# A decoder layer on one core: the first pair of batches prepared in another order

**Profiler page.** One profiled execution on the slowest core, in us unless ns is written; L12 is line 12 of the kernel. 1 busy time (PEld: TensorE's weight loads), 2 busy tenths in 40 slices (PEclk: granted clock), 3 DMA queues, 4 the chain that ended last, 5 costly groups with the idle time before them and its releaser, 6 DMA issues.

```text
span 765.1 us, 19319 instructions
## 1 busy us (share of the span) xinstructions
PE 726.2 (95%) x7812; PEld 546.4 (71%) x7812; DVE 587.3 (77%) x1223; ACT 551.3 (72%) x1124; POOL 41.7 (5%) x79
## 2 busy tenths in 40 slices
PE   7978999999999999999999999999999999997897
PEld 4844687767776777687768776877677777645596
DVE  4346889797979797979797979797979796328853
ACT  4424888888888888888888888888888879405231
POOL 3000000000000000000000000000000000022300
PEclk8556999999999999999999999999999999999999
DMA  7100062000000000000000000000000000000000
GB/s 164 69 2 31 1 175 78 32 2 31 2 32 2 31 2 32 2 32 2 31 3 32 2 32 1 32 2 32 1 2 2 2 2 2 27 5 1 1 2 25
DMA packets 9051, 18.39 MB, mean 24 GB/s; under 512 B 987, under 2 KB 4579, under 8 KB 8868
## 3 DMA queue, kind: packets, MB, share of 16 engines
q1 hardware_dynamic: 8036, 17.00, 7.2%
q10 hardware_dynamic: 928, 0.15, 0.2%
HBM read 16.24 MB, written 0.46 MB: 22 GB/s over the span
## 4 chain that ended last, share of the span: by engine, by line
PE 58%; DVE 19%; ACT 17%; issue 5%; POOL 0%; DVEq 0%; ACTq 0%
DVE mx L1271 8%; PE bank L661 7%; PE bank L662 6%; PE bank L663 5%; PE bank L639 5%; PE bank L680 5%; DVE plo L1285 5%; PE bank L682 4%; PE bank L681 4%; ACT phi L1088 4%; ACT prob L1086 4%; PE bank L838 3%; ACT cT L1000 2%; PE bank L591 2%; ACT kb L1043 2%
## 5 line engine op out<-in xcount | busy, mean ns | idle before, releaser
L1285 DVE TENSOR_TENSOR plo<-prob,phi 125x512 f16<-125x512 f32 (+1 forms) x384 | 236.1, 618 | 61.0 <-ACT phi L1088 58.5
L1086 ACT ACTIVATE prob<-bank 125x512 f32<-125x512 f32 (+1 forms) x384 | 210.4, 548 | 75.8 <-PE bank L663 72.7
L1271 DVE TENSOR_REDUCE mx<-bank 128x1 f32<-128x500 f32 x336 | 216.2, 671 | 3.5 <-PE bank L639 3.5
L1088 ACT ACTIVATE phi<-bank 125x512 f16<-125x512 f32 (+1 forms) x384 | 210.3, 548 | 0.0
L680 PE MATMUL bank<-cs,phi 125*128 125x97 f16 x1344 | 205.7, 207 | 0.5 <-DVE plo L1285 0.5
L682 PE MATMUL bank<-cs,plo 125*128 125x97 f16 x1344 | 204.9, 206 | 0.0
L681 PE MATMUL bank<-cs,phi 125*128 125x96 f16 x1344 | 204.3, 206 | 0.0
L681 PEld LDWEIGHTS bank<-cs,phi 125*128 125x128 f16 x1344 | 130.8, 97 | 31.7 <-issue 0.3
L680 PEld LDWEIGHTS bank<-cs,phi 125*128 125x128 f16 x1344 | 130.1, 97 | 27.7 <-DVE plo L1285 9.5
L661 PE MATMUL bank<-qhi,cT 97*125 97x512 f16 (+1 forms) x384 | 141.0, 367 | 1.0 <-ACT phi L1088 0.6
L639 PE MATMUL bank<-cT,qhi 96*128 96x500 f16 x336 | 130.2, 389 | 12.0 <-DVE mx L1271 10.5
(11 more groups left out here) (233 smaller groups left out, 902.4 us busy)
## 6 DMA issues: line engine op xcount, KB each, us to landing
cf<-in_ctx SPq DMA_DIRECT2D x16, 562.5 KB
fc<-in_L_ffn_fc2s SPq DMA_DIRECT2D x1, 2048.0 KB, 18.8
wkv<-in_L_xattn_Wkv SPq DMA_DIRECT2D x1, 768.0 KB, 8.8
wq<-in_L_xattn_Wq SPq DMA_DIRECT2D x1, 512.0 KB, 4.6
wproj<-in_L_xattn_Wproj SPq DMA_DIRECT2D x1, 512.0 KB, 11.2
x1p<-x SPq DMA_DIRECT2D x2, 224.0 KB
out<-res SPq DMA_DIRECT2D x2, 224.0 KB, 2.7
xin<-in_x SPq DMA_DIRECT2D x1, 224.0 KB
```

Source lines behind the costliest of these rows:

```text
L1086: act.activation(prob[i % 3][:, 0:HW[g]], src, ACT.Exp).then_inc(prob_ready, 1)
L1088: act.activation(phi[i % 3][:, 0:HW[g]], src, ACT.Exp).then_inc(phi_ready, 1)
L1271: dve.tensor_reduce(mx[:, j // GROUPS, j % GROUPS:j % GROUPS + 1], mx_bank(b, j)[:, 0:GW], X, ALU.max).then_inc(mx_done, 1)
L1285: dve.tensor_tensor(plo[i % 3][:, 0:HW[g]], prob[i % 3][:, 0:HW[g]], phi[i % 3][:, 0:HW[g]], ALU.subtract).then_inc(plo_ready, 1)
```

**Starting point.**

| what | value |
| --- | --- |
| measured time, median of 3 | 766.14 us |
| the profiled execution's own time | 766.8 us |
| span of its trace | 765.1 us |
| PE busy over the span | 726.2 us (95%) |
| DVE busy | 587.3 us (77%) |
| ACT busy | 551.3 us (72%) |

**Reference program.**

```python
x = x + attn(layernorm(x), W_qkv, b_qkv, W_out, b_out)       # softmax(q k), / sqrt(128), v, W_out
x = x + xattn(layernorm(x), ctx, Wq, Wkv, Wproj, bproj)      # q = x Wq; k, v = ctx Wkv
x = x + ffn(layernorm(x), gate_w, ln_gamma, ln_beta, fc1s, b1s, fc2s, b2s)
...
def xattn(x, y, Wq, Wkv, Wproj, bproj):
    q = heads(x @ Wq); k, v = split_heads(y @ Wkv)
    atten = softmax(einsum('bhid,bhjd->bhij', q, k) * 64 ** -0.5)
    return merge(einsum('bhij,bhjd->bhid', atten, v)) @ Wproj + bproj
```

**Modification.** All of it lies ahead of the first scores, but for two waits on constants at the tail. Six steps (S1, PT1, c1, q1, q2, q3) get banks of their own that nothing holds then. VectorE (DVE) masks q and k where ScalarE (ACT) did. The load of Wkv is cut in two, with the context of batch 0 between the halves. Constants that only the tail reads are made last on GpSimd (POOL), and two fills move to DVE. The products for U, which only the tail reads, move from between the steps of self-attention to between the maxima, but for the first group. All four query products go ahead of the maxima. PE runs dummy matmuls (`first_warm`) in several waits: 17 at the start where 22 were, and up to 25 further ones. The computed values are the same.

```diff
-        ORDER = [[(n, 0) for n in FIRST] + [("c0", 0), ("c1", 0), ("c2", 0), ("c0", 1)],
-                 [(n, 0) for n in SECOND[0] + SECOND[1]]]
+        ORDER = [[(n, 0) for n in ("xT", "qkv", "S0", "PT0", "c0", "c2")] + [("c0", 1)],
+                 [(n, 0) for n in SECOND[0] + ["x1T", "q0"]]]
...
+        FREE = [("S1", 0), ("PT1", 0), ("c1", 0), ("q1", 0), ("q2", 0), ("q3", 0)]
+        FREE_BANK = [5, 4, 5, 4, 0, 1]
...
-        M_BANK, U_BANK = [0, 1, 2, 3], [4, 5, 0, 1]
+        T_BANK, M_BANK, U_BANK = [0, 1, 2, 3, 4, 4], [0, 1, 2, 3], [5, 5, 5, 5]
...
+        WARM = [17, 2, 2, 5, 3, 3, 2, 2, 1, 1, 1, 3]
+        FIRST_CONSTS = 7
...
-            sp.dma_start(wkv[:, :], Wkv).then_inc(ld_wkv, 16)
+            sp.dma_start(wkv[:, 0:H * DK], Wkv[:, 0:H * DK]).then_inc(ld_wkv, 16)
+            sp.dma_start(cf[0][:, :, :], ctx_768[0].rearrange("(p c) e -> p c e", p=KP)).then_inc(ld_ctx[0], 16)
+            sp.dma_start(wkv[:, H * DK:2 * H * DK], Wkv[:, H * DK:2 * H * DK]).then_inc(ld_wv, 16)
             sp.dma_start(wproj[:, :, :], Wproj.rearrange("(a p) c -> p a c", p=P)).then_inc(ld_wproj, 16)
-            sp.dma_start(cf[0][:, :, :], ctx_768[0].rearrange("(p c) e -> p c e", p=KP)).then_inc(ld_ctx[0], 16)
...
-            def make_u(g):
-
-                if g == 0:
+            def make_u(g, k):
+
+                if g == 0 and k == 0:
+                    pe.wait_ge(wT_ready, 5)
+                    pe.wait_ge(cT_ready, 2)
+                    pe.wait_ge(ld_wproj, 16)
+                if g == 2 and k == 0:
                     pe.wait_ge(wT_ready, 6)
-                    pe.wait_ge(ld_wproj, 16)
-                if g >= 2:
-                    pe.wait_ge(mu_ready, g - 1)
-                    pe.wait_ge(mlo_ready, g - 1)
-                for k in range(4):
-                    a, q = 4 * (g // 2) + k, g % 2
-                    ins = pe.matmul(bank[U_BANK[g]][0:E, k * P:(k + 1) * P], wvT[q * DK:(q + 1) * DK, a, :],
-                                    wproj[q * DK:(q + 1) * DK, a, :], start=True, stop=True)
-                ins.then_inc(mu_full, 1)
+                if g >= 1 and k == 0:
+                    pe.wait_ge(mu_ready, 4 + g)
+                a, q = 4 * (g // 2) + k, g % 2
+                ins = pe.matmul(bank[U_BANK[g]][0:E, k * P:(k + 1) * P], wvT[q * DK:(q + 1) * DK, a, :],
+                                wproj[q * DK:(q + 1) * DK, a, :], start=True, stop=True)
+                if k == 3:
+                    ins.then_inc(mu_full, 1)
+
+            def first_warm(m, count):
+
+                for _ in range(count):
+                    pe.matmul(bank[m][:, :], phi[0][:, 0:P], phi[0][:, :], start=True, stop=True)
 
             pe.wait_ge(warm_ready, 1)
-            for _ in range(22):
-                pe.matmul(SC[1][:, :], phi[0][:, 0:P], phi[0][:, :], start=True, stop=True)
-            pe.wait_ge(const_ready, CONSTS)
+            first_warm(5, WARM[0])
+            pe.wait_ge(const_ready, FIRST_CONSTS)
             prep("xT", 0)
+            first_warm(5, WARM[1])
+            pe.wait_ge(ld_qkv, 16)
+            prep("qkv", 0)
             pe.wait_ge(ld_wq, 16)
             turn_weight(0)
-            pe.wait_ge(ld_qkv, 16)
-            prep("qkv", 0)
             turn_weight(1)
+            first_warm(5, WARM[2])
             pe.wait_ge(ld_wkv, 16)
             turn_weight(2)
             turn_weight(3)
+            first_warm(5, WARM[3])
+            prep("S0", 0)
+            prep("S1", 0)
+            for g in range(4):
+                make_m(g)
             pe.wait_ge(ld_small, LD_SMALL)
             pe.wait_ge(bvb_ready, 1)
             pe.matmul(MISC[1][:, 0:C], bvb[:, :], wout[:, :], start=True, stop=True).then_inc(bias_full, 1)
-            prep("S0", 0)
-            make_m(0)
-            prep("S1", 0)
-            make_m(1)
-            make_m(2)
-            make_m(3)
-            pe.wait_ge(pads_ready, 4)
+            pe.wait_ge(pads_ready, 3)
+            pe.wait_ge(ep_pad_ready, 1)
+            first_warm(4, WARM[4])
             prep("PT0", 0)
             prep("PT1", 0)
+            pe.wait_ge(vones_ready, 1)
+            pe.wait_ge(bias_ready, 1)
+            first_warm(7, WARM[5])
+            prep("c0", 0)
+            prep("PV", 0)
+            prep("c1", 0)
+            pe.wait_ge(ld_wv, 16)
             turn_weight(4)
-            turn_weight(5)
-            pe.wait_ge(ones_ready, 1)
-            prep("PV", 0)
-            prep("c0", 0)
+            pe.wait_ge(mlo_ready, 1)
+            first_warm(0, WARM[6])
             prep("aoT", 0)
-            make_u(0)
-            prep("c1", 0)
+            first_warm(0, WARM[7])
             prep("y", 0)
-            make_u(1)
+            for k in range(4):
+                make_u(0, k)
+            first_warm(0, WARM[8])
             prep("c2", 0)
             prep("x1T", 0)
-            make_u(2)
-            make_u(3)
+            first_warm(0, WARM[9])
             pe.wait_ge(mlo_ready, 4)
-            j = 0
             for g in range(QG):
                 prep(f"q{g}", 0)
-                for _ in range(3):
-                    if g:
-                        maximum(0, j)
-                        j += 1
-            for j in range(j, NMAX):
+            j = 0
+            for j in range(NMAX):
+                if j == 6:
+                    pe.wait_ge(qlo_ready, QG)
+                    turn_weight(5)
+                if 7 <= j < 19:
+                    make_u(1 + (j - 7) // 4, (j - 7) % 4)
                 maximum(0, j)
+                if j >= 16:
+                    first_warm(1, WARM[10])
+            first_warm(1, WARM[11])
             pe.wait_ge(mu_ready, 8)
-            pe.wait_ge(ones_ready, 9)
+            pe.wait_ge(ones_ready, 8)
             for g in range(2):
                 turn_maxima(0, g)
             scores(0, 0)
...
             prep("xT", 0)
-            turn_weight(0)
             act.wait_ge(pads_ready, 2)
             act.wait_ge(ld_bias, 48)
             prep("qkv", 0)
-            turn_weight(1)
-            act.wait_ge(mask_ready, 1)
-            prep("maskq", 0)
-            prep("maskk", 0)
-            turn_weight(2)
-            turn_weight(3)
+            for g in range(4):
+                turn_weight(g)
+            split_context(0)
             make_m(0)
-            act.wait_ge(pads_ready, 3)
+            make_m(1)
+            act.wait_ge(ep_pad_ready, 1)
             prep("exp", 0)
-            for g in range(1, 4):
-                make_m(g)
+            make_m(2)
             prep("PT0", 0)
             prep("PT1", 0)
-            split_context(0)
+            make_m(3)
+            prep("c0", 0)
+            prep("c1", 0)
+            prep("aoT", 0)
             turn_weight(4)
-            turn_weight(5)
-            prep("aoT", 0)
-            prep("c0", 0)
-            make_u(0)
-            prep("c1", 0)
-            make_u(1)
             prep("x1T", 0)
             prep("c2", 0)
-            make_u(2)
-            make_u(3)
+            make_u(0)
             for g in range(QG):
                 prep(f"q{g}", 0)
+            turn_weight(5)
+            for g in range(1, 4):
+                make_u(g)
             split_context(1)
+            act.wait_ge(mask_ready, 2)
             take_maxima(0, 0)
...
+                elif name == "masks":
+                    dve.wait_ge(qkv_ready, q + 1)
+                    for j in range(QJ):
+                        dve.tensor_scalar(qb[:, :, :, j, :], qs[:, :, :, 0:N], quadmask[:, j:j + 1], None, ALU.mult)
+                    for g in range(H // QJ):
+                        ins = dve.tensor_scalar(kb[:, :, g, :, :].rearrange("c a b n -> c a (b n)"), kT[:, :, :],
+                                                groupmask[:, g:g + 1], None, ALU.mult)
+                    ins.then_inc(q_masked, 1)
...
             dve.memset(phi[0][:, :], 1.0).then_inc(warm_ready, 1)
+            dve.memset(ep[:, :, :, :], 0.0).then_inc(ep_pad_ready, 1)
+            dve.memset(cT[0][E:E + 1, 0, :, :], 1.0).then_inc(ones_ready, 1)
             dve.wait_ge(ld_x0, 32)
             prep("stats1", 0)
-            dve.wait_ge(const_ready, CONSTS)
+            dve.wait_ge(const_ready, FIRST_CONSTS)
...
             prep("qkv", 0)
-            for i in range(2):
-                dve.memset(cT[i][E:E + 1, 0, :, :], 1.0).then_inc(ones_ready, 1)
+            dve.wait_ge(mask_ready, 2)
+            prep("masks", 0)
             for i in range(3):
                 dve.memset(cs[i][0:KP, 0, :, E:E + 1], 1.0).then_inc(ones_ready, 1)
                 dve.memset(cs[i][0:KP, 1, :, E:E + 1], 0.0).then_inc(ones_ready, 1)
+            prep("S0", 0)
+            prep("S1", 0)
             dve.wait_ge(bias_full, 1)
             dve.wait_ge(ld_small, LD_SMALL)
             dve.tensor_tensor(bout[:, :], MISC[1][:, 0:C], bout[:, :], ALU.add).then_inc(bias_ready, 1)
-            prep("S0", 0)
-            make_m(0)
-            prep("S1", 0)
-            for g in range(1, 4):
```

(81 more changed lines are left out.)

**Forecast.** It took the engine-to-engine chain before the first scores, with TensorE at half clock, as the bound, VectorE limiting the maxima; 3 + 5 + 5 + 2.5 + 4.5 = 20 us, plus 0.5, less 1.5, gave 19 us: 747 us, range 742 to 755.

**After the run.** Faster: a run takes 1.3% less time than it did.

The changed kernel takes 757.08 us, the median of 4 runs (754.70 to 757.95), against 766.47 us for the kernel before (4 runs). The ratio is 0.9867, with a 95% interval of 0.9850 to 0.9884: 9.4 us faster, half of what was forecast, and outside the range of 742 to 755.

A forecast was written before the change was run, and what follows sets the result against it.

The forecast's parts named there:

- VectorE sets the pace of the maxima: Queries and maxima stage: VectorE is the limit; U's products inside the maxima save about 2.5 us, 21 maxima up to 1.5 us.
- The clock may fall in the norm or in the half-busy maxima: Norm of x1 and maxima: if dummies don't keep the clock up, 5 to 8 us return, about 753 us; chance 35%.
- The query parts no longer wait behind one another: Query steps ahead of the maxima: they stop waiting behind one another, saving 3 us.
- the 7 us forecast for the queries, U and the maxima together: Queries to negated maxima: 2.5 us for U's products plus 4.5 us for queries and maxima.
- The scores of self-attention start 3 us sooner: Start and masks: qkv about 1.3 us earlier, VectorE masking in half ScalarE's time; self-attention scores about 3 us sooner.
- Self-attention gains 5 us by near full clock and 5 us by waits, less 1.5 us: Self-attention: some 5 us from clock, another 5 us from waits; 1.5 us off for context copies and unseen waits.
- The first chunks: First chunks after the preparation: some 0.5 us saved.
- The strongest case for slower: Preparation and first chunks: dummies and context copy land on the chain, clock still falls, less is prepared; about 769 us.

**Why the prediction was right on the direction and wrong on the size.**

The main cause of the measured outcome: the change saves 9.8 us up to the point where the queries can start, and in the next stage loses 0.7 us where 7 us more were to be saved, because it puts the products for U between the maxima, where TensorE runs at half clock. There one product for a maximum (0.53 us) and one for U (0.67 us) take 1.20 us per maximum, against 0.72 us when VectorE sets the pace. With U's products, and the turn of the weights they need, moved ahead of the queries, the kernel took 749.4 us instead of 757.1 us, and the stage of the maxima 16.1 us instead of 23.6 us. Of those 7.5 us, twelve maxima at 0.48 us each are 5.8 us. The rest is the turn of the last weights (0.3 us), two waits until ScalarE had copied U out of its one bank (0.5 us together), dummies and U behind the same product (0.6 us), and a clock that fell 3 us sooner.

- **VectorE sets the pace of the maxima, so the products for U, 2.92 us ahead of the queries, are nearly free between them (2.5 us), and at full clock the maxima save 1.5 us more.** This step failed. Before the change a pair of maxima took 1.44 us, VectorE's 1.27 us and a short wait, but TensorE was already busy for 4.13 of 5 us there at half clock (55 to 60 us). The forecast called VectorE the limit and never added U's product to TensorE's share of each maximum. (The forecast's counts of products are counts of passes: its last 16 products for U are 8 products in two passes each, its last 24 for M are 12. Their times stand.) With more dummies in the first maxima and U left among them, one run held both clocks inside the stage: the same instructions took 0.70 us per maximum at full clock and 1.19 us at half clock.
- **The clock may fall in the norm or in the half-busy maxima, and then 5 to 8 us return, about 753 us.** The event was the right one and its price wrong. The clock fell at 35 us, after a us in which TensorE, waiting on VectorE, was busy for 0.37 us, and it came back at about 55 us. In the kernel with U ahead of the queries the clock fell too, and that kernel took 749.4 us. So a fallen clock in the maxima alone costs little: the stage took 16.1 us with half clock for about 10 of them and, with U out, dummies behind every maximum and the clock held, 14.3 us (42.08 to 56.38 us of a run that took 758.08 us for other reasons). It's dear only together with U. That product of two causes was in neither case of the forecast, and the range ended at 755 us.
- **The query parts no longer wait behind one another, 3 us.** The waits went: ScalarE copied the four parts in 2.31 us from 30.12 us on, where the copies had started at 42.54, 45.25, 48.98 and 52.70 us. It is not seen in the sum, as the stage from x1Tlo, the last input of the queries, to the negated maxima, the last output of this preparation, took 26.6 us after and 25.8 us before. With U moved out of the maxima it took 19.9 us, 5.9 us less than before, so the 7 us forecast for the queries, U and the maxima together would have been nearly right for that order.
- **The scores of self-attention start 3 us sooner: 1.3 us by an earlier qkv, the rest by VectorE's masks.** One us came, and 1.0 to 2.1 us in the five traces of kernels with the new start. The masks behaved: 3.2 us on ScalarE became 1.6 us on VectorE. But qkv came later, not sooner: its first copy starts at 9.94 us where it had been 9.38 us, and in the four other traces of the new start at 8.27 to 9.73 us. The first 17 dummies took 6.83 us in this trace, 14 of them 0.43 us apart, as at half clock, and the 22 before took 6.28 us. In a run that differed only in later dummies the same 17 took 5.16 us. The Trainium skill, in "TensorE: Matmul & The Clock Gate", Part 1, says that the number of slow matmuls at a kernel's start varies from run to run; these traces agree, and the size of a warm-up block can't be priced from one trace of it.
- **Self-attention gains 5 us by near full clock and 5 us by waits, less 1.5 us.** Right, in both parts: from the first score product to x1Tlo 24.4 us became 15.6 us, 8.8 us less. M's 16 products take 2.71 us, PV's 1.83 us where it had been 3.18 us. With only the 17 dummies at the start left, the clock was at half from about 12 us on, the same stage took 21.2 us, and the kernel 763.6 us. So the order alone gave 3.2 us of the 8.8 us, and the clock that the dummies held 5.7 us.
- **The first chunks, 0.5 us.** It was 1.5 us, all of it within 41 us of the negated maxima. The clock is back by 56 us, ahead of the first scores, where before it came back six us after them. The runs agree: from the negated maxima to the first norm of the tail took 611.9 to 612.1 us in the three traces with the clock back by the first scores, and 612.9 to 613.6 us in the three where it came later.
- **The strongest case for slower**, dummies and context copy on the chain and the clock falling all the same, 769 us: parts of it are there. The chain of work that ended last begins, after the change, with 13.0 us for the context's transfer, and ScalarE splits the context ahead of the exponential, whose input is ready at 16.87 us and which starts at 18.52 us. They cost less than the rest saves. Moving that copy behind the exponential was not tried.

**What to carry to other kernels.**

Before work is moved into an engine's gaps, add its time to what that engine already does there, with both taken at the clock that the stage really has. Dummy matmuls pay where each bridges a known wait, as they did here through self-attention (6.5 us), but their number is fixed and the wait isn't: a transfer that ended 1.6 us later emptied TensorE, and that run lost its clock for 17 us; in another run a start that was 1.7 us shorter did the same for 7 us. When two changes meet in one stage, here filler work and a clock that falls, try each without the other before either is blamed.

**What the runs showed of the hardware that was not expected.**

- The granted clock reads 1.00 from 0 to 5 us while the dummies there start 0.43 us apart, twice the 0.21 us that they take later. The column doesn't show the state in which the engine starts; the matmuls' own spacing does.
- How long the slow start lasts differs from run to run: the same 17 matmuls took 5.16 to 6.83 us in five traces.
- After the change TensorE was busy for 4.75 us or more of every 5 us from 40 to 55 us, and the granted clock stayed at 0.50; it read 0.81 in the us after, with the last dummies in a row. By the busy time of the rows it can't be told why only then. The Trainium skill, in "TensorE: Matmul & The Clock Gate", Part 1, calls the slow state the default, from which activity releases the engine. The trace agrees as far as the rise came with TensorE busy; the 15 us of busy rows ahead of it at 0.50 stay unexplained.
- The spread between runs of one kernel goes with this clock: 8.6 us between the fastest and the slowest of four runs with U ahead of the queries and dummies behind every maximum, in the order of their mean clocks of 0.995 to 0.983, while the kernel with U ahead of the queries and the original dummies stayed within 0.7 us. One run of the four was traced, so that the clock makes the whole spread is not shown.
- The tail, from its first norm on, took 86.6 to 86.7 us in three of the six traces and 88.0 us in the other three, though their code is the same there but for two waits on constants. In the first three the clock fell twice for some 3 us each before 740 us (707 to 711 and 724 to 728 us after the change), in the others once for nearly 7 us (724 to 730 us in the run of 758.08 us). A difference of 1.4 us between two single traces can be this alone.
